# Four layers of a convolution-attention hybrid on one core: layer 2 attention with stationary values and weights in two fp32r parts, beside rewrites of layer 0, layer 1 and the short filter

## The chip, the cores and the metric

The program runs on one core of a Trainium2 chip. The metric is the device time of one execution in microseconds, the median of several. The core's engines are TensorE (PE), VectorE (DVE), ScalarE (ACT), GpSimd (POOL) and SyncE (SP, which issues the DMAs here); each takes its instructions in order and waits on semaphores.

## The reference, cut to what matters

```python
# x: [2, 128, 64, 64] f32; _gn, _ln_t: normalisation without learned parameters
x = x + L0(_gn(x))            # two 7x7 neighbourhood attentions, 4 heads, then a layer norm
x = x + L1(_gn(x))            # selective scan (Mamba), 256 inner channels, 16 states
t = tokens(x)                 # [2, 4096, 128]
t = t + L2_attn(_ln_t(t))     # causal attention, one head of 128
t = t + L2_ffn(_ln_t(t))      # mixture of 8 experts, top 2
t = t + L3_attn(_ln_t(t))     # causal attention, 8 heads of 16
t = t + L3_ffn(_ln_t(t))      # spectral filters over the sequence, and 3 short taps

# L0, one of two rounds, per query and head: 49 keys of its window
attn = softmax(q @ kw + bias); out = (attn @ vw) @ w_p.T + b_p

# L1, per channel d and state n
xc = silu(conv4(xin)); dt, B, C = split(xc @ x_proj_w.T)
delta = softplus(dt @ dt_proj_w.T + dt_proj_b)
h = exp(delta * A) * h + delta * B * xc          # along 4096 tokens
y = (sum_n h * C + xc * D) * silu(z); out = y @ out_proj_w.T

# L2_attn
attn = softmax(q @ k.T / sqrt(4096) + causal); out = attn @ v
```

## The kernel before, in words

The stages follow one another with barriers between them, and inside a stage the order of each engine is written out by hand; semaphore counts tie the engines together. The residual `X` stays in SBUF as 128 channels by 8192 tokens.

Layer 0 (`neighbourhood`, line 1818) runs twice over 64 tiles of 8x16 queries of both images' grids. For a tile, POOL copies its 330 keys and 128 queries into dense tiles (`take`, L1887 and L1888), PE projects them (L1920 to L1927), scores each of four heads (L1936), DVE adds the bias table and takes the lowest negated score (`lowest`, L2054), ACT takes the exponential and its sum (L1994), DVE inverts the sums of two heads at a time (L2060), POOL scales the 330 weights of each head by its inverse (`norm`, L1899), PE turns them (L1944), ACT and DVE copy the turned weights (L2000, L2066), PE weighs the values (L1954), ACT copies the mean (L2004), PE projects it back (L1964) and ACT adds it to the result (L2010). In one round of the loop the scores of tile t, the turns of t-1 and the weighing of t-2 are in flight.

Layer 1 (`selective_scan`, line 2148) runs over 8 chunks of 512 tokens for each of two images. A chunk has 32 units, 16 states times two halves of the channels. For a unit, ACT makes the decay exp(delta * a) in SBUF (L2341, a ring of 8), PE spreads the state's B row over 128 partitions (L2252) and ACT copies it (L2328), POOL multiplies it with delta * x to the drive (L2387), DVE scans (L2449), copies the last column as the state for the next chunk (L2455) and multiplies with the spread C row in PSUM (`weigh`, L2458), and PE sums over states by a product with the identity (L2277). Between the units, at slots of their own, the engines prepare the next chunk: projection, the four taps of the convolution on DVE (L2406, L2409), SiLU on ACT, the rows of dt, B and C, and the softplus in steps spread over ACT, DVE and POOL (L2365 to L2436). After its last unit a chunk is gated (L2472, L2476), projected out and added.

Layer 2 attention (`attention_l2`, line 987) projects q, k and v for an image (`project_qkv`, line 1035; q and k in two fp32r parts) and runs `causal_attention` (line 316) over 8 superblocks of 512 queries. Block (s, j) is 128 keys by those queries; an image has 144. PE computes every score twice, once for the maxima (queries on partitions, three fp32r products) and once for the weights (keys on partitions, L1019 and L1027); DVE reduces the maxima (L510), splits them into three bf16 parts that PE subtracts, ACT takes the exponential (L479), and PE weighs: the weights are stationary, 128 queries at a time, and the values with a column of ones move in f32 (L430), so the denominators come out as a 129th column. `add_attention` (line 556) turns the result and adds it to `X`.

The filters of layer 3 (`filters_l3`, line 1313) transform the filter's spectra in a block of their own (`filter_spectra`, line 1343), load and mix the matrices (`filter_inputs`, line 1391), and in `short_filter` (line 1492) turn the tokens, store them to DRAM and load them back regrouped, apply three taps and transform the signal, whose pieces are stored for `long_filter`.

## Time and profile before

| | us |
|---|---|
| median of 2 runs | 7794.77 (7790.28 to 7799.26) |
| profiled execution, its own time | 7789.9 |
| its span | 7788.1 |
| mean granted clock of TensorE | 0.888 of full speed |
| PE busy | 6335.8 (81%) |
| DVE busy | 5382.7 (69%) |
| ACT busy | 3543.7 (46%) |
| POOL busy | 2177.6 (28%) |

The span is what the profile covers of one execution; what the time has more lies around it. Busy time is the time in which an engine works on instructions; waits on semaphores are not in it. A matmul's end is modelled. The granted clock is the share of TensorE's full clock that the chip allowed it. "Idle before" a row is the time in which its engine stood still ahead of it, with the instruction that released it. All times are microseconds unless marked ns; L1899 is line 1899 of the kernel before.

### The profile page before, as it was taken

To read this page: it belongs to the slowest core of one execution; us is meant where nothing else is said; L and a number is where in the kernel's file an instruction comes from. 1 tells how busy PE (TensorE), PEld (TensorE's weight loads), DVE (VectorE), ACT (ScalarE), POOL (GpSimd) and SP (SyncE) were. 2 spreads that over 40 slices of the span, in tenths; PEclk is the share of its full clock that TensorE was granted. 3 is DMA by queue.
4 is the path that set the end of the run, shared out by engine and by line. 5 is a ranking of instruction groups with operands and counts; after the bars stand their busy time and mean duration, and the time that the engine had idled before them with its cause. 6 is when DMAs were issued, how large, how long until landed. Compare 5 with 4: busy or idle time off the path is not lost. (4 is left out here: it accounts for less than half of the span.)

```text
span 7788.1 us, 101699 instructions
## 1 busy us (share of the span) xinstructions
PE 6335.8 (81%) x31647; PEld 3603.5 (46%) x31647; DVE 5382.7 (69%) x10269; ACT 3543.7 (46%) x5996; POOL 2177.6 (28%) x1870
## 2 busy tenths in 40 slices
PE   5767746676667669999876999999997489999998
PEld 3545512222222226767432333333332148888886
DVE  5555558888888873233366788888885328888887
ACT  3656534434444441222202366666665235555554
POOL 5767715555555540000100000000000113233231
PEclk9999976777777779999888799999998689999999
DMA  1000000000000000000002100000001342222221
GB/s 41 2 8 2 2 9 1 0 0 0 0 0 0 0 1 1 1 1 1 4 0 90 34 23 23 23 22 20 22 13 59 98 106 56 57 50 57 55 57 46
DMA packets 150852, 191.52 MB, mean 25 GB/s; under 512 B 40604, under 2 KB 128260, under 8 KB 147716
## 3 DMA queue, kind: packets, MB, share of 16 engines
q1 hardware_dynamic: 150388, 185.78, 10.0%
q8 instruction: 237, 3.88, 0.2%
q14 instruction: 227, 1.86, 0.1%
HBM read 140.88 MB, written 44.30 MB: 24 GB/s over the span
## 5 line engine op out<-in xcount | busy, mean ns | idle before, releaser
L904 DVE TENSOR_REDUCE l3s_part_max<-l3s_max_ps 128x1 f32<-128x512 f32 (+3 forms) x2304 | 1350.3, 640 | 265.8 <-PE l3s_max_ps L826 192.9
L883 ACT ACTIVATE l3s_weights<-l3s_exp_ps 128x1024 f32<-128x1024 f32 (+3 forms) x1152 | 1036.3, 952 | 672.4 <-PE l3s_exp_ps L805 411.7
L2387 POOL TENSOR_TENSOR ss_drive<-ss_dx,ss_b_row 128x512 f32<-128x512 f32 x512 | 815.5, 1608 | 677.6 <-ACT ss_b_row L2328 378.5
L2449 DVE TENSOR_TENSOR_SCAN ss_h<-ss_decay,ss_state,ss_drive 128x512 f32<-128x512 f32 x512 | 883.6, 1728 | 169.3 <-ACT ss_decay L2341 130.2
L2277 PE MATMUL ss_y_ps<-ss_hc,ident 128*128 128x512 f32 x1024 | 775.1, 859 | 271.5 <-DVE ss_hc L2458 271.4
L1719 ACT ACTIVATE lf_w<-lf_w_ps 128x512 fp32r<-128x512 f32 x1024 | 653.5, 644 | 624.7 <-PE lf_w_ps L1660 601.4
L1752 DVE TENSOR_TENSOR lf_w<-lf_w_ps,lf_w 128x512 fp32r<-128x512 f32 x1024 | 700.0, 685 | 279.7 <-ACT lf_w L1719 279.3
L826 PE MATMUL l3s_max_ps<-l3s_k,l3s_q 48*128 48x512 f32 (+3 forms) x2304 | 746.4, 476 | 91.7 <-DVE l3s_part_max L904 35.9
L1660 PE MATMUL lf_w_ps<-lf_toep,lf_u 128*128 128x512 f32 x3072 | 757.3, 395 | 16.9 <-POOL lf_toep L1642 16.0
L1678 PE MATMUL lf_y_ps<-lf_w,stu_nk 128*128 128x512 f32 x3072 | 741.9, 390 | 0.0
L826 PEld LDWEIGHTS l3s_max_ps<-l3s_k,l3s_q 48*128 48x128 f32 x2304 | 324.3, 191 | 755.7 <-DVE l3s_part_max L904 636.5
L1660 PEld LDWEIGHTS lf_w_ps<-lf_toep,lf_u 128*128 128x128 f32 x3072 | 578.3, 188 | 153.2 <-issue 17.7
L1678 PEld LDWEIGHTS lf_y_ps<-lf_w,stu_nk 128*128 128x128 f32 x3072 | 576.6, 188 | 126.7
L1899 POOL TENSOR_SCALAR na_prob<-na_prob,na_recip 128x330 f32<-128x330 f32 x512 | 570.1, 1126 | 189.3 <-DVE na_recip L2060 189.3
L850 PE MATMUL l3s_out_ps<-l3s_weights,l_v_all 128*32 128x512 f32 (+3 forms) x4608 | 601.5, 585 | 0.0
L2328 ACT ACTIVATE ss_b_row<-ss_b_ps 128x512 f32<-128x512 f32 x260 | 154.5, 594 | 885.5 <-PE ss_b_ps L2252 657.3
L968 POOL TENSOR_TENSOR l3f_ctx<-l3f_ctx,l3f_inv 128x512 f32<-128x512 f32 x16 | 19.7, 1266 | 1861.2 <-DMA l3f_inv<-l_inv 1861.2
L2277 PEld LDWEIGHTS ss_y_ps<-ss_hc,ident 128*128 128x128 f32 x1024 | 250.4, 265 | 575.3 <-DVE ss_hc L2458 500.0
L1642 POOL TENSOR_TENSOR lf_toep<-stu_toep_raw,lf_toep 128x520 fp32r<-128x520 f32 x256 | 360.3, 1427 | 362.9 <-ACT lf_toep L1710 362.9
L510 DVE TENSOR_REDUCE l2s_part_max<-l2s_max_ps 128x1 f32<-128x512 f32 (+3 forms) x288 | 185.0, 647 | 389.6 <-PE l2s_max_ps L1019 342.1
L479 ACT ACTIVATE l2s_weights<-l2s_exp_ps 128x512 f32<-128x512 f32 (+3 forms) x288 | 161.9, 562 | 621.8 <-PE l2s_exp_ps L1027 466.8
L805 PE MATMUL l3s_exp_ps<-l3s_q,l3s_k 50*128 50x512 f32 (+3 forms) x2304 | 414.7, 407 | 3.7 <-ACT l3s_weights L883 2.7
(340 smaller groups left out, 10120.9 us busy)
## 6 DMA issues: line engine op xcount, KB each, us to landing
stu_toep_raw<-stu_spectra SPq DMA_DIRECT2D x256, 260.0 KB, 5.0
l_qk<-l3p_part SPq DMA_DIRECT2D x8, 2048.0 KB, 10.5
l3s_q<-l_qk SPq DMA_DIRECT2D x64, 128.0 KB
l3s_k<-l_qk SPq DMA_DIRECT2D x64, 128.0 KB
l_ctx<-l3s_out SPq DMA_DIRECT2D x256, 32.0 KB
stu_u_freq<-sf_u_hat SPq DMA_DIRECT2D x64, 128.0 KB, 2.4
lf_u_raw<-stu_u_freq SPq DMA_DIRECT2D x64, 128.0 KB, 5.5
X<-x SPq DMA_DIRECT2D x2, 2048.0 KB, 10.4
```

The costliest lines, as they stand in the source:

```text
L826: mm = pe.matmul(max_ps[:, g % M_RING, 0:width], q[p % 2][r:r + QROWS, (SB * s + t) * P:(SB * s + t + 1) * P], kk[p % 2][r:r + QROWS, ck * ...
L850: mm = pe.matmul(out_ps[r:r + 32, q0:CH], v_all[:, at:at + 32], weights[:, e % PW_RING, u, q0:CH], start=(j < 2), stop=(j >= SB * s + SB - ...
L883: act.activation(weights[:, e % PW_RING, :, q0:CH], exp_ps[:, e % E_RING, :, q0:CH], ACT.Exp, scale=scale)\
L904: dve.tensor_reduce(part_max[:, u, t, ck:ck + 1], max_ps[:, g % M_RING, 0:width], AX, ALU.max).then_inc(reduced, 1)
L1660: mm = pe.matmul(w_ps[:, n % WP, :], u[un][:, i, b, par, :], toep[tn][:, i, g, :, late:late + SUB * KG], start=(un + tn == 0), stop=(un == 1))
L1678: mm = pe.matmul(out, nk[nn][:, a, k0 + j, :], w[wn][:, G % WB, j, :, :, :].rearrange("p b x a -> p (b x a)"), start=(g == 0 and j == 0 an ...
L1719: act.activation(w[0][:, G % WB, :, b, :, par], w_of(n), ACT.Copy).then_inc(high, 1)
L1752: dve.tensor_tensor(w[1][:, G % WB, :, b, :, par], w_of(n), w[0][:, G % WB, :, b, :, par].bitcast(F32), ALU.subtract)\
L1899: pool.tensor_scalar(prob[:, g % PROB_RING, :], prob[:, g % PROB_RING, :], recip[:, t % RING, h:h + 1], None, ALU.mult).then_inc(normed, 1)
L2277: pe.matmul(y_ps[:, v % 2, :], k["ident"][:, :], hc[:, v % HC_RING, :], start=(v < 2), stop=(v >= UNITS - 2)).then_inc(S["summed"], 1)
L2387: pool.tensor_tensor(drive[:, s % U_RING, :], dx[:, ch.buf, half, :], b_row[:, n % B_RING, :], ALU.mult)\
L2449: dve.tensor_tensor_scan(h[:, s % H_RING, :], decay[:, s % A_RING, :], drive[:, s % U_RING, :], state[:, s:s + 1], ALU.mult, ALU.add).then ...
```

## The change

It touches layers 0, 1, 2 (attention) and the filters of layer 3 up to the long filter. The mixture of experts, layer 3 attention and `long_filter` issue the instructions that they issued before. The diff, cut to its core:

Layer 0. POOL's scaling of the weights goes. The unscaled weights are turned and weigh the values, and DVE scales the mean by the turned inverse; the ring of turned weights has two places, the mean's copy on ACT goes, the output bias is folded through the projection once (`shift`), and a tile's finish is one round later.

```diff
-            def norm(t, h):
-                g = t * NH0 + h
-                pool.wait_ge(inverted, t * 2 + h // 2 + 1)
-                pool.tensor_scalar(prob[:, g % PROB_RING, :], prob[:, g % PROB_RING, :], recip[:, t % RING, h:h + 1],
-                                   None, ALU.mult).then_inc(normed, 1)
...
+            def turn_inverse(t):
+                pe.wait_ge(inverted, t + 1)
...
+                pe.matmul(s_ps[:, 1, 384:CH], recip[:, t % RING, :, :].rearrange("p h d -> p (h d)"), k["ident"][:, :],
+                          start=True, stop=True, skip_group_check=True).then_inc(spread, 1)
...
-            for t in range(NT + 2):
+            for t in range(NT + 3):
                 if t < NT:
                     score(t)
...
+                if 3 <= t:
+                    finish(t - 3)
+                if 2 <= t < NT + 2:
+                    turn_inverse(t - 2)
+                    weigh(t - 2)
...
+            def invert(t):
+                dve.wait_ge(p_ready, (t + 1) * NH0)
+                need(dve, spread, t + 1 - RING)
+                dve.reciprocal(recip[:, t % RING, :, :], total[:, t % RING, :].unsqueeze(2).to_broadcast([P, NH0, D0]))\
...
+            def mean(t):
+                dve.wait_ge(spread, t + 1)
+                dve.tensor_copy(inv_t[:, :], s_ps[:, 1, 384:CH]).then_inc(spread_copied, 1)
...
+                dve.tensor_tensor(mean_t[:, t % RING, :], s_ps[:, 0, 384:CH], inv_t[:, :], ALU.mult).then_inc(mean_made, 1)
```

On DVE the program of a layer 0 tile read before, from the last head's `lowest` on (the ISA rows are `lowest`, L2054, and the read of its result; `na_recip` holds inverses, `na_qt` and `na_vt` the projected queries and values):

```order
L2054 ISA na_low 128x1
L2066 COPY na_prob_t<-na_t_ps 110x384
L2060 RECIPROCAL na_recip<-na_total 128x2
L2043 TENSOR_SCALAR na_qt<-na_qv_ps,na_bias 128x128
L2045 COPY na_vt<-na_qv_ps 110x384
L2066 COPY na_prob_t<-na_t_ps 110x384
L2060 RECIPROCAL na_recip<-na_total 128x2
```

and now:

```order
L1967 ISA na_low 128x1
L1987 COPY na_prob_t<-na_t_ps 110x384
L1973 RECIPROCAL na_recip<-na_total 128x128
L1956 TENSOR_SCALAR na_qt<-na_qv_ps,na_bias 128x128
L1958 COPY na_vt<-na_qv_ps 110x384
L1978 COPY na_inv_t<-na_s_ps 128x128
L1982 TENSOR_TENSOR na_mean_t<-na_s_ps,na_inv_t 128x128
L1987 COPY na_prob_t<-na_t_ps 110x384
```

The two small reciprocals became one over 128 columns (each head's inverse 32 times), and the copy of the turned inverse and the product that scales the mean stand ahead of the second copy of weights.

Layer 1. The decay goes to PSUM (a ring of 3) and the drive is made for both halves at once, from B rows that a DMA spreads: the rows are stored to DRAM and four loads of 1 MB each per chunk bring four states' rows to all partitions, in two buffers. The products with C and the sums over states go by states, too. The state is copied by ACT. The convolution's taps are folded into the projection, eight f32 matmuls on PE; SiLU goes through tanh; the softplus has its ReLU on ACT and its error on DVE. Rings are 3 (decay) and 2; the tail of a first chunk is worked off in the second.

```diff
-A_RING, U_RING, H_RING, HC_RING, B_RING = 8, 4, 4, 4, 4
+A_RING, U_RING, H_RING, HC_RING, B_RING, B_GROUP = 3, 2, 2, 2, 2, 4
+TAIL_AT = 12
...
+            def load(ch, group):
+                spread = bass.AP(tensor=rows_dram, offset=(ch.buf * NST + group * B_GROUP) * CH, ap=[[0, P], [1, B_GROUP * CH]])
+                sp.dma_start(b_row[:, group % B_RING, :, :].rearrange("p n t -> p (n t)"), spread)\
+                  .then_inc(b_loaded[group % B_RING], 16)
...
+            steps = [(10, parts_of_x), (14, tanh_of_z), (18, copy_rows), (20, magnitude), (22, log)]
...
+            def decay(ch, s):
...
+                act.activation(decay_ps[:, s % A_RING, :], delta[:, ch.buf, half, :], ACT.Exp, scale=a[:, half, n:n + 1])\
...
+            def keep(ch, n):
...
+                act.activation(state[:, n, :], h[:, n % H_RING, :, CH - 1], ACT.Copy).then_inc(S["kept"], 1)
...
+                    pool.tensor_tensor(drive[:, n % U_RING, :, :], dx[:, ch.buf, :, :], row, ALU.mult).then_inc(S["driven"], 1)
...
+            steps = [(12, make_x), (15, make_gate), (19, low_rows), (22, round_off), (23, log_error), (24, add_error), (25, make_delta)]
...
+            def scan(ch, n, half):
+                s = 2 * n + half
+                dve.wait_ge(S["decayed"], ch.unit(UNITS, s + 1))
+                dve.tensor_tensor_scan(h[:, n % H_RING, half, :], decay_ps[:, s % A_RING, :], drive[:, n % U_RING, half, :],
+                                       state[:, n, half:half + 1], ALU.mult, ALU.add).then_inc(S["scanned"], 1)
...
+                dve.tensor_tensor(hc[:, n % HC_RING, :, :], h[:, n % H_RING, :, :], row, ALU.mult).then_inc(S["weighed"], 1)
```

On DVE one unit of layer 1 with a tap of the convolution read before (the ISA rows are waits; the scan stands under the name of its form, `ss_hc` is the product with C):

```order
L2448 ISA
L2449 SCALAR_TENSOR_TENSOR ss_h<-ss_decay,ss_state,ss_drive 128x512
L2454 ISA
L2455 COPY ss_state<-ss_h 128x1
L2456 ISA
L2457 ISA
L2458 TENSOR_TENSOR ss_hc<-ss_h,ss_c_ps 128x512
L2408 ISA
L2409 SCALAR_TENSOR_TENSOR ss_conv<-ss_xin,mb_cols,ss_conv 128x512
```

and one state, two units, now:

```order
L2413 SCALAR_TENSOR_TENSOR ss_h<-ss_decay_ps,ss_state,ss_drive 128x512
L2412 ISA
L2413 SCALAR_TENSOR_TENSOR ss_h<-ss_decay_ps,ss_state,ss_drive 128x512
L2417 ISA
L2418 ISA
L2420 ISA
L2422 TENSOR_TENSOR ss_hc<-ss_h,ss_c_ps 128x1024
```

The state copies and the taps left DVE, the two products of a state are one of 1024 columns, and the scans read their decay from a tile in PSUM.

Layer 2. The values are stationary, in two fp32r parts, and the weights move in two parts: ACT takes the exponential twice (in f32 and rounded to fp32r), POOL subtracts to the low part, and PE weighs with three fp32r products of 512 columns. DVE sums the weights over blocks in PSUM, PE adds them over the keys once per superblock with a matrix of ones, and the quotient is made on DVE and added to `X` by POOL; `add_attention` is gone. The projection has two buffers and splits v as well.

```diff
+L2_MAX, L2_EXP, L2_W, L2_LAG = 2, 2, 4, 3
...
+                pe.wait_ge(high_made, g + 1)
+                pe.matmul(out, v[0][:, j, :], high[:, at, q0:CH], start=(j == 0), stop=False, skip_group_check=True)
+                pe.matmul(out, v[1][:, j, :], high[:, at, q0:CH], start=False, stop=False, skip_group_check=True)
+                pe.wait_ge(low_made, g + 1)
+                pe.matmul(out, v[0][:, j, :], low[:, at, q0:CH], start=False, stop=(j == SB * s + SB - 1), skip_group_check=True)\
...
+                act.activation(full[:, g % L2_W, q0:CH], exp_ps[:, place % L2_EXP, q0:CH], ACT.Exp, scale=scale).then_inc(weighted, 1)
+                act.activation(high[:, g % L2_W, q0:CH], exp_ps[:, place % L2_EXP, q0:CH], ACT.Exp, scale=scale).then_inc(high_made, 1)
...
+                    dve.tensor_tensor(acc_ps[:, q0:CH], acc_ps[:, q0:CH], part, ALU.add).then_inc(summed, 1)
...
+                dve.reciprocal(recip[:, :], den[:, :]).then_inc(inverted, 1)
...
-        ps = m.ps(f"{tag}_ps", [P, 4, CH])
+        ps = m.ps(f"{tag}_ps", [P, 2, 3, CH])
```

On PE some blocks near the end of a superblock read before (`l2s_out_ps` is the weighing, `l2s_exp_ps` the score for the weights, `l2s_max_ps` that for the maxima of the next superblock):

```order
L430 MATMUL l2s_out_ps<-l_v,l2s_weights 128x129 x4
L1019 MATMUL l2s_exp_ps<-l_q,l_k 128x384 x3
L1027 MATMUL l2s_exp_ps<-l_minus_max,l_ones 128x384
L414 MATMUL l2s_exp_ps<-causalT,ident 128x128
L1019 MATMUL l2s_max_ps<-l_k,l_q 128x512 x6
```

and now:

```order
L796 MATMUL l2s_exp_ps<-l_q,l_k 128x384 x3
L823 MATMUL l2s_exp_ps<-l_minus_max,l_ones 128x384
L825 MATMUL l2s_exp_ps<-causalT,ident 128x128
L796 MATMUL l2s_max_ps<-l_k,l_q 128x512 x6
L807 MATMUL l2s_max_ps<-causal,ident 128x128
L843 MATMUL l2s_out_ps<-l2s_high,l_v 128x512
L844 MATMUL l2s_out_ps<-l2s_high,l_v 128x512
L846 MATMUL l2s_out_ps<-l2s_low,l_v 128x512
```

Four f32 products of 129 columns (eight records in the trace) became three fp32r products of 512, and a block is weighed three blocks after its score instead of two.

Filters. The work of `filter_spectra` moves into the block of `filter_inputs`. In `short_filter` the tokens are picked with a stride while they are turned, so that they need no trip through DRAM; the transform is 32 matmuls of 512 columns against a table of 128 columns, in place of 128 records of half that height, and PE runs it ahead of the three taps.

```diff
-                sp.dma_start(u_time.ap()[b, j0:j0 + 4].rearrange("j r d -> r j d"), turned[:, g % UT, :, :]).then_inc(turned_stored[g % UT], 16)
...
+            for n in range(PIECES):
+                pe.wait_ge(copied, n // 2 + 1)
+                if n >= QB:
+                    pe.wait_ge(taken, n - QB + 1)
+                pe.matmul(f_ps[:, n % QB, :], table[:, n % 2, :], u_sub[:, n // 2, :, :].rearrange("p g d -> p (g d)"),
+                          start=True, stop=True).then_inc(transformed, 1)
             for g in range(NCH):
```

## Rows read from the trace of the kernel before

**Rows 1.** Stages by engine: span us, each engine's busy us (x instructions), granted clock, DMA share, GB/s.
```profile
50.00:968.00 918.00, 663.03 (x7168) 490.15 (x7168) 515.14 (x1828) 530.86 (x1665) 677.90 (x804) 0.97 0.04 4
1178.00:2865.00 1687.00, 1156.17 (x1905) 439.11 (x1905) 1436.26 (x1875) 702.98 (x1064) 928.33 (x564) 0.73 0.00 0
2954.00:3370.00 416.00, 405.07 (x2240) 294.28 (x2240) 124.23 (x252) 85.74 (x152) 0.00 (x0) 0.99 0.00 1
6078.00:6098.00 20.00, 13.96 (x16) 4.28 (x16) 2.75 (x4) 2.37 (x4) 0.00 (x0) 0.50 0.27 81
6340.00:7788.00 1448.00, 1416.67 (x6144) 1154.88 (x6144) 1204.53 (x2052) 785.68 (x1289) 419.90 (x319) 0.99 0.27 55
```

**Rows 2.** Timeline of a layer 0 tile: start us, us, engine, line, operation, [idle before <-releaser].
```profile
305.87 0.84 PE L1936 MATMUL na_s_ps<-na_kt,na_qt 32*128 32x330 f32 x8
...
306.95 2.21 POOL L1899 TENSOR_SCALAR na_prob<-na_prob,na_recip 128x330 f32<-128x330 f32 x2 [1.62 <-DVE na_recip L2060]
...
312.54 0.84 PE L1936 MATMUL na_s_ps<-na_kt,na_qt 32*128 32x330 f32 x8
```

**Rows 3.** Groups by line (shapes apart): busy us, mean ns of one, idle before, releasers.
```profile
L2449 DVE TENSOR_TENSOR_SCAN ss_h<-ss_decay,ss_state,ss_drive 128x512 f32<-128x512 f32 x512 | 883.6, 1728 | 169.3 <-ACT ss_decay L2341 130.2 <-POOL ss_drive L2387 37.1
...
L1899 POOL TENSOR_SCALAR na_prob<-na_prob,na_recip 128x330 f32<-128x330 f32 x512 | 570.1, 1126 | 189.3 <-DVE na_recip L2060 189.3
...
L2066 DVE COPY na_prob_t<-na_t_ps 110x384 f32<-110x384 f32 x256 | 142.0, 555 | 80.2 <-PE na_t_ps L1944 80.2
...
L2060 DVE RECIPROCAL na_recip<-na_total 128x2 f32<-128x2 f32 x256 | 42.5, 166 | 61.4 <-ACT na_prob L1994 61.2
```

**Rows 4.** Tile ss_h, layer 1: duration ns min/median/max, first and last start.
```profile
L2449 DVE TENSOR_TENSOR_SCAN ss_h<-ss_decay,ss_state,ss_drive x512: 1256/1591/2681, 1180.2 to 2850.3; 128x512 f32<-128x512 f32 x171
...
L2458 DVE TENSOR_TENSOR ss_hc<-ss_h,ss_c_ps x512: 668/672/681, 1184.6 to 2852.2; 128x512 f32<-128x512 f32 x171
```

**Rows 5.** Tile l3f_small, after layer 3 attention: the wide reciprocal.
```profile
L975 DVE RECIPROCAL l3f_small<-l3f_den x1: 3353/3353/3353, 5998.8 to 5998.8; 128x512 f32<-128x512 f32 x1
```

**Rows 6.** Tile ss_conv, layer 1: the taps of the convolution.
```profile
L2409 DVE SCALAR_TENSOR_TENSOR ss_conv<-ss_xin,mb_cols,ss_conv x108: 736/740/746, 1154.2 to 2793.1; 128x512 f32<-128x512 f32 x108
```

**Rows 7.** Tile ss_relu, layer 1: the sum with the rounding error.
```profile
L2433 DVE TENSOR_TENSOR ss_relu<-ss_relu,ss_err x36: 684/1052/1758, 1173.8 to 2840.5; 128x512 f32<-128x512 f32 x36
```

**Rows 8.** Timeline of POOL before the first drives of layer 1.
```profile
1176.37 2.34 POOL L2369 TENSOR_TENSOR ss_dx<-ss_delta,ss_xc 128x1024 f32<-128x1024 f32 x1 [2.61 <-DVE ss_delta L2436]
```

**Rows 9.** DMA issues from 6000 to 6345: operation, count, KB each, median us to landing.
```profile
sf_u_sub<-stu_u_time SPq DMA_DIRECT2D x4, 1024.0 KB, 9.5
...
l_inv<-l3f_small SPq DMA_DIRECT2D x1, 256.0 KB, 19.2
```

**Rows 10.** Timeline of a block of layer 2 attention.
```profile
3289.13 0.95 PE L1019 MATMUL l2s_exp_ps<-l_q,l_k 128*128 128x512 f32 x3
...
3290.32 1.16 PE L430 MATMUL l2s_out_ps<-l_v,l2s_weights 128*128 128x129 f32 x8
...
3290.43 0.60 ACT L479 ACTIVATE l2s_weights<-l2s_exp_ps 128x512 f32<-128x512 f32 x1 [1.51 <-PE l2s_exp_ps L1027]
...
3291.24 0.48 PE L1019 MATMUL l2s_exp_ps<-l_q,l_k 128*128 128x512 f32 x1
```

**Rows 11.** Timeline of the short filter and the long filter's start.
```profile
6241.97 1.28 ACT L1573 ACTIVATE sf_turned<-sf_t_ps 128x512 f32<-128x512 f32 x2 [12.10 <-DMA stu_u_time<-sf_turned]
...
6244.38 43.30 PE L1551 MATMUL sf_ps<-stu_xn,stu_mu 128*128 128x512 f32 x96
...
6319.61 11.85 SPq L1533 DMA_DIRECT2D stu_u_freq<-sf_u_hat  x17
...
6341.65 3.75 PE L1660 MATMUL lf_w_ps<-lf_toep,lf_u 128*128 128x512 f32 x8 [16.03 <-POOL lf_toep L1642]
```

**Rows 12.** Timeline of the projection of layer 2: PE at the start of a chunk.
```profile
2936.99 0.67 PE L1054 MATMUL l2p_ps<-l_xn,l_w 128*128 128x512 f32 x1 [1.21 <-DVE l_v L1075]
```

**Rows 13.** A stretch of layer 1, columns as in rows 1.
```profile
1200.00:1220.00 20.00, 14.79 (x18) 5.01 (x18) 20.00 (x25) 6.28 (x10) 7.75 (x6) 0.50 0.00 0
```

1125 lines of the change are left out of this document (540 added, 585 removed).

## The prediction

> **What bounds the kernel now.** I read the table by stage first, because 81% of TensorE over the whole span is a mean over stages with different limits. It shows four kinds of stage [rows 1]. Layer 0 (50 to 968 us) has no engine above 74%: POOL has 678 of 918 us, PE 663, DVE 515. The scan of layer 1 (1178 to 2865) is DVE's: 1436 of 1687 us, with PE at a granted clock of 0.73. Layer 2 attention (2954 to 3370, and once more for the second image) is PE's, 405 of 416 us at 0.99. The last stage, the long filter (6340 to 7788), is PE's as well, 1417 of 1448, and its code does not change; nor do the mixture of experts and the attention of layer 3. So only layers 0, 1, 2a and the start of the filters can move.
>
> Second, the order of time inside one layer 0 tile. The score of one tile starts at 305.87 and that of the next at 312.54, so a tile takes 6.67 us [rows 2]. POOL's first pair of normalisations starts at 306.95 after 1.62 us idle; the four take 4 x 1.126 = 4.5 us [rows 3], and the two copies of the next tile's windows and that wait fill the rest. PE and DVE wait for POOL's loop, not the other way round.
>
> Third, the groups by line. The scan has 512 instructions with a mean of 1728 ns, and before them DVE sat idle 169.3 us, 130.2 of it for ACT's decay [rows 3]. Its own spread is 1256 to 2681 ns, while the product with C, which reads one tile of PSUM, lies between 668 and 681 ns [rows 4]. The two share their engine and their surroundings (POOL makes drives in both); what differs is that all the long inputs of the scan lie in SBUF.
>
> **Layer 0.** Removed: POOL's four normalisations, ACT's copy of the mean. Added: one reciprocal over 128x128, one PE turn of it, a copy and a product of 128 columns on DVE. Without POOL, the next limits are DVE and PE. DVE's work before is 515.14 / 128 tiles = 4.02 us, PE's 663.03 / 128 = 5.18 [rows 1]. The reciprocal of 512 columns took 3.353 us [rows 5], so 128 columns are 0.84 if it goes by columns (estimate), and two old ones of 0.17 go: +0.5. The copy and the product are each below the 0.555 of the 384-column copy [rows 3]; I take 0.3 each. DVE 5.1, PE 5.18 + 0.2 = 5.4, whose ends are modelled and partly overlap. With a handover or so a tile I take 5.5. Bounds: 5.0 (PE's records overlap) and 6.1 (DVE waits for the spread inverse, the PE turn being queued behind finish). 128 x (6.67 - 5.5) = 150, less one more pipeline iteration in each of the two layers (10): **-140**, from -60 to -210.
>
> **Layer 1.** Per chunk of 512 tokens, 1687 / 16 = 105.4 us before, of which DVE works 89.8 and idles 15.7 [rows 1]. After, on DVE:
> - 32 scans with the decay read from PSUM: 32 x 1.26 (the shortest of before [rows 4]) = 40.3. Other end: unchanged, 1.73.
> - 16 products of 1024 instead of 32 of 512: at most 32 x 0.672 = 21.5 [rows 4].
> - The state copies go to ACT, the six taps and two first taps to PE (eight f32 matmuls).
> - Side work: two 1024-column operations for x and the gate at 2 x 0.740 each [rows 6], six halves of error, sum and delta at 0.68 [rows 7], the low rows and the rounding some 2.0, the end of the chunk four at 0.75: 12.
> Together 74. The idle time I keep at 15.7, which gives 89.7: fewer waits for decays (ACT has no B rows to copy), but a new one where ACT's magnitude, queued before the next decay, waits for DVE's low rows and PE's dt, and one at the end of each second chunk, where gate, tail and copy run in a row. POOL's drives grow to one of 1024 columns per state, 2.34 us alone [rows 8]: 16 + 1 of them are 40 us, well below the chunk. For PE, which is often at its lower clock level and now has eight f32 matmuls more to fit in, I add 3. That is 93; 16 x (105.4 - 93) = 198. Each of the two images starts with a store and a load of the B rows before its first drive, about one landing of 9.5 [rows 9]: -20. **-178**, from 0 to -330.
>
> The Trainium skill (SBUF — State Buffer, Who interferes with whom) says that a VectorE instruction with two SBUF inputs contends with a GpSimd instruction that reads SBUF, and one with a single SBUF input does not. The trace agrees for the product with C (668 to 681) and for the sum in relu, 684 to 1758 [rows 7], but the taps of the convolution with two SBUF inputs kept to 736 to 746 in 108 cases [rows 6]. By this rule the new side work of two inputs waits out a whole drive each time, which is a rival below.
>
> **Layer 2 attention.** A full block without a score for maxima runs from 3289.13 to 3291.24, 2.11 us, 0.92 of it the eight f32 records of the weighing (3290.32 to 3291.24) [rows 10]. Three fp32r matmuls of 512 columns replace them; in the long filter 6144 of them took 1416.67 us, 0.231 each [rows 1], so 0.69: -0.23. 144 blocks an image count as 132 full ones (the diagonal ones are narrower): 2 x 132 x 0.23 = -61. Against it: 16 f32 matmuls of the denominators at 0.9 (96 records in 43.30, two a matmul [rows 11]) = +14, and about 1 us at each of the 16 superblocks, because the split of the maxima is now queued on DVE between sums of weights: +16. The turn of the result at each image's end goes, a reciprocal of 3.353 [rows 5] and a product take its place: -4. The projection waits 1.21 us in each of its 16 chunks for DVE's copy [rows 12]; with two buffers that goes: -20. What covers ACT's second exp (2 x 0.60 [rows 10]), DVE's sum beside its maxima, and POOL's low part is PE's 1.9 a block. **-55**, from -100 to +60.
>
> **Filters.** The stage of its own for the spectra, 20 us [rows 1], moves beside the load of the matrices: -18. In the short filter the trip through DRAM goes, in which ACT stood still 12.10 us for stores [rows 11], and the transform comes before the matrices' 43.30 us. The transform is paced by SP's stores, 17 in 11.85 us, 0.70 each [rows 11]; 64 take 45, of which the last eight pieces' stores lie beside the matrices. Transposes 14 + about 34 + 43 from 6218 end near 6309, and some 11 us later the long filter starts, against 6341.65 [rows 11]: -22. **-40**, from -10 to -55.
>
> **Sum.** -140 - 178 - 55 - 40 = -413. The profiled execution took 7789.9 us (span 7788.1), so 7377; the median of the runs is 4.9 higher. I say 7380.
>
> **Rivals.**
> - Locks: each of the four two-input side operations of a chunk (x, error, sum, delta) waits out a drive of 2.34 [rows 8], 9.4 against the 5 or so that lie in the kept idle time and the +3. 16 x 4.4 = +70: 7450. For it the 1758 of the sum, against it the taps [rows 6, 7]. The skill's page named above states this rule.
> - The scan is not shortened, or PE is the bound of layer 1. If its 1.73 stays with the decay in PSUM: 32 x 0.47 = +15 a chunk, 7620. If PE stays at its lower level, 1.2 GHz, as from 1200 to 1220 (0.50, PE busy 14.79 of 20 [rows 13]): 49 f32 matmuls at 1.8 and 16 fp32r at 0.46 are 96 of work a chunk, about 107 with handovers: +224, 7600. Against both: the shortest scans, and PE's mean of 0.73 with as much to do.
> - Faster: PE's records of layer 0 overlap (5.2 a tile) and the idle time of layer 1 halves with the decays no longer late (83 a chunk): -38 - 160: 7180.
> - In layer 2 another engine takes PE's place: DVE with maximum, sum, copy and a reciprocal, or ACT with two exps whose score must wait. At 2.3 a block instead of 1.88: +111, 7490.
> - Slower: the drives wait for the B rows. A chunk now loads four broadcast tiles of 1 MB into two buffers; a buffer's turn is its load and the 14.8 us in which four states use it, and a chunk has two turns. At 9.5 us for 1 MB [rows 9] two turns are 49, hidden under 93. But 256 KB from DVE's tile took 19.2 [rows 9]; at that rate 1 MB is 77, the chunk 184, and the kernel 7790 - 235 + 16 x 79 = 8810. It gives back all that the other layers save from about 45 us a load (a chunk of 120).
>
> **How the numbers follow.** Forecast 0.52 (its own range 7290 to 7470), locks 0.12, scan or PE clock 0.14, faster 0.12, layer 2 0.06, loads 0.04. A range of 7200 to 7600 leaves out part of the faster case, some of the third and the loads. What a measurement of this kernel can tell from no change is 2%, 156 us, so below 7639 is faster: all of the forecast, locks, faster and layer 2 cases (0.82) and 0.09 of the third, 0.91. The rest of the third and loads between 25 and 45 us lie within 2%: 0.06. Slower: 0.03.
>
> **What would show it.** Score to score in layer 0 about 5.5 us with DVE or PE nearly full; scans with a mean below 1.35 us and a narrow spread; 93 us between the ends of chunks, 1490 for the stage; POOL not waiting for loads; in layer 2 blocks of 1.9 with PE still above 95%; the stretch from the end of layer 3 attention to the long filter's first matmul, 264 us (6078 to 6342), shrunk to about 224. Wrong if scans keep their 1.6, if DVE's idle time names the drive or PE, or if PE of layer 2 falls below 90%.

## The result, and the profile after

The changed kernel takes 7371.16 us (median of 2 runs, 7366.83 to 7375.5) against 7794.77 before: the ratio is 0.9457, with a 95% interval of 0.9416 to 0.9497. The forecast was 7380, faster. Its profiled execution has a span of 7373.7 and a mean granted clock of 0.905.

Because the stages follow one another, the two traces can be laid side by side from the first instruction of a stage to the first of the next (starts and ends of the instructions on the tiles named; differences are of the unrounded times):

| stretch | before | after | measured | predicted |
|---|---|---|---|---|
| layer 0, first score (`na_s_ps`) to the last addition to its result | 912.6 | 756.7 | -155.9 | -140 |
| from there to the end of layer 1's last output projection (it reads `ss_y`) | 1890.5 | 1719.1 | -171.4 | -178 |
| layer 2 attention with its projections (`l2p_ps` to the last addition to `X`) | 869.1 | 839.9 | -29.2 | -55 |
| end of layer 3 attention to the long filter (`l3f_mix_ps` to `lf_w_ps`) | 267.0 | 217.9 | -49.2 | -40 |
| layer 3 attention, code unchanged | 1782.4 | 1770.7 | -11.6 | 0 |
| all the rest, long filter included | | | +3 | 0 |

The stages of after, in the columns of [rows 1]:

```profile
55.00:812.00 757.00, 666.33 (x7416) 511.42 (x7416) 630.86 (x1955) 496.81 (x1537) 120.56 (x290) 0.98 0.05 5
1028.00:2531.00 1503.00, 1044.72 (x1851) 409.78 (x1851) 1120.69 (x952) 585.23 (x1058) 640.82 (x273) 0.78 0.13 47
2617.60:3012.00 394.40, 373.85 (x1552) 247.28 (x1552) 227.08 (x369) 150.87 (x296) 181.33 (x152) 0.97 0.00 1
5833.00:5927.00 94.00, 82.79 (x224) 39.23 (x224) 12.02 (x16) 32.83 (x56) 2.88 (x3) 0.94 0.43 94
5927.00:7373.00 1446.00, 1416.08 (x6144) 1154.43 (x6144) 1204.47 (x2052) 786.12 (x1289) 418.28 (x318) 0.99 0.27 55
```

These answer to the first, second, third and last of [rows 1]; the fourth here is the short filter. In layer 0 POOL, which had 678 of 918 us, is down to 121, and PE and DVE stand at 88% and 83% of the stretch: two engines are near their limit instead of one in the way of all. In layer 1 DVE's work fell from 1436 to 1121 us, but its share of the stretch fell too, from 85% to 75%. The third of [rows 1] reaches into the second image's projection; the attention of the first image alone was, before:

```profile
2954.00:3355.00 401.00, 393.77 (x2193) 287.48 (x2194) 117.31 (x241) 80.97 (x144) 0.00 (x0) 0.99 0.00 1
```

So in layer 2 PE works 374 of 394 us where it had 394 of 401: 20 us less work, and 13 us more waiting. The long filter is the same to 0.3 us.

Three groups by line of layer 1, and the new reciprocal of layer 0 (columns as in [rows 3]):

```profile
L2413 DVE TENSOR_TENSOR_SCAN ss_h<-ss_decay_ps,ss_state,ss_drive 128x512 f32<-128x512 f32 x512 | 639.0, 1272 | 222.3 <-ACT ss_decay_ps L2308 200.5 <-POOL ss_drive L2352 20.8
...
L2352 POOL TENSOR_TENSOR ss_drive<-ss_dx,ss_b_row 128x1024 f32<-128x1024 f32 x256 | 603.0, 2358 | 772.0 <-DVE ss_h L2413 770.8 <-POOL ss_dx L2339 0.8
...
L2422 DVE TENSOR_TENSOR ss_hc<-ss_h,ss_c_ps 128x1024 f32<-128x1024 f32 x256 | 312.5, 1221 | 103.0 <-DVE ss_h L2413 86.5 <-PE ss_y_ps L2247 9.5 <-PE ss_c_ps L2221 7.0
...
L1973 DVE RECIPROCAL na_recip<-na_total 128x128 f32<-128x128 f32 x128 | 120.7, 943 | 0.0
```

The scan's mean went from 1728 to 1272 ns, the forecast 1.26. POOL's drive of 1024 columns takes 2358 ns, the product with C 1221 for both halves where two halves took 1344. The 943 ns of the reciprocal stand against the 0.84 us that was estimated by columns from [rows 5].

The timeline of one tile of layer 0 after (columns as in [rows 2], to which its first and last row answer):

```profile
301.32 0.84 PE L1845 MATMUL na_s_ps<-na_kt,na_qt 32*128 32x330 f32 x8 [0.24 <-DVE na_mean_t L1982]
...
304.31 0.94 DVE L1973 RECIPROCAL na_recip<-na_total 128x128 f32<-128x128 f32 x1
...
306.11 0.29 DVE L1982 TENSOR_TENSOR na_mean_t<-na_s_ps,na_inv_t 128x128 f32<-128x128 f32 x1
...
306.66 0.56 PE L1845 MATMUL na_s_ps<-na_kt,na_qt 32*128 32x330 f32 x4 [0.24 <-DVE na_mean_t L1982]
```

Score to score is 5.34 us, from 6.67. The row to read is the last: PE's score waits for DVE's scaled mean, so it is now DVE's chain that ends last. The median over all tiles is 5.34 us as well, from 6.66.

### The profile page after: what moved, and what is told of

The parts are those of the page before. It is cut to its first block and busy times, and to the rows that moved or that the text cites. A ratio compares the mean times of both kernels' runs of the same rounds, so it can differ in the third digit from the quotient of the medians.

```text
span 7373.7 us, 96720 instructions
## 1 busy us (share of the span) xinstructions
PE 6172.5 (84%) x30519; PEld 3518.0 (48%) x30519; DVE 5401.8 (73%) x9730; ACT 3541.5 (48%) x6184; POOL 1695.8 (23%) x1370
## 5 line engine op out<-in xcount | busy, mean ns | idle before, releaser
L2413 DVE TENSOR_TENSOR_SCAN ss_h<-ss_decay_ps,ss_state,ss_drive 128x512 f32<-128x512 f32 x512 | 639.0, 1272 | 222.3 <-ACT ss_decay_ps L2308 200.5
L2352 POOL TENSOR_TENSOR ss_drive<-ss_dx,ss_b_row 128x1024 f32<-128x1024 f32 x256 | 603.0, 2358 | 772.0 <-DVE ss_h L2413 770.8
L2247 PE MATMUL ss_y_ps<-ss_hc,ident 128*128 128x512 f32 x1024 | 651.5, 771 | 0.0
L2221 PE MATMUL ss_c_ps<-mb_dbl,mb_pick 104*128 104x512 f32 x258 | 173.0, 670 | 384.7 <-DVE ss_hc L2422 384.4
L2308 ACT ACTIVATE ss_decay_ps<-ss_delta,mb_a 128x512 f32<-128x512 f32 x512 | 345.7, 687 | 283.0 <-DVE ss_h L2413 281.1
L904 POOL TENSOR_TENSOR l2s_low<-l2s_full,l2s_high 128x512 fp32r<-128x512 f32 (+3 forms) x288 | 342.9, 1192 | 457.9 <-ACT l2s_high L877 418.9
L1913 ACT ACTIVATE na_prob<-na_neg,na_low 128x330 f32<-128x330 f32 x512 | 287.7, 563 | 208.7 <-DVE na_low L1967 208.7
L2422 DVE TENSOR_TENSOR ss_hc<-ss_h,ss_c_ps 128x1024 f32<-128x1024 f32 x256 | 312.5, 1221 | 103.0 <-DVE ss_h L2413 86.5
```

The lines of the kernel that those rows point to most:

```text
L2247: mm = pe.matmul(y_ps[:, half, :], k["ident"][:, :], hc[:, n % HC_RING, half, :], start=(n == 0), stop=(n == NST - 1), skip_group_check=True)
L2352: pool.tensor_tensor(drive[:, n % U_RING, :, :], dx[:, ch.buf, :, :], row, ALU.mult).then_inc(S["driven"], 1)
L2413: dve.tensor_tensor_scan(h[:, n % H_RING, half, :], decay_ps[:, s % A_RING, :], drive[:, n % U_RING, half, :], state[:, n, half:half + 1], ...
```

## The experiments

Eleven kernels ran. Each is the changed kernel with the edit shown, unless it says otherwise, and its median stands against 7371.

### Layer 1: why the scans became short

```diff
-        g_ps, decay_ps = m.ps("ss_g_ps", [P, NHF, CH]), m.ps("ss_decay_ps", [P, A_RING, CH])
+        g_ps, decay_ps = m.ps("ss_g_ps", [P, NHF, CH]), m.sb("ss_decay", [P, A_RING, CH])
...
+        mag, ln1 = tanh_x, half_x
```

> The changed kernel with one edit in layer 1: the decay is written to SBUF again (the same ring of 3; two scratch tiles share memory with dead ones to make room). Theory, the scan's length comes from POOL reading SBUF while a scan with two long SBUF inputs runs: scans go from a mean of 1.27 us to 1.6 or more, their longest above 2.3, POOL's drives above 2.36, and the time from 7371 to 7500 to 7620. Rival, the scan became short because POOL issues half as many drives and no other work: scans stay at 1.27 to 1.35 and the time within 20 us of 7371.

Measured: 7490.39, +119. The scan's group by line, and its row in the view of its tile (min/median/max), of this kernel:

```profile
L2414 DVE TENSOR_TENSOR_SCAN ss_h<-ss_decay,ss_state,ss_drive 128x512 f32<-128x512 f32 x512 | 796.6, 1584 | 180.8 <-ACT ss_decay L2309 159.0 <-POOL ss_drive L2353 20.9
```

```profile
L2414 DVE TENSOR_TENSOR_SCAN ss_h<-ss_decay,ss_state,ss_drive x512: 1250/1276/3302, 1029.6 to 2629.1; 128x512 f32<-128x512 f32 x171
```

The mean is 1584 instead of 1272 and the longest 3302, which is one undisturbed scan of 1276 and 2.03 us more, most of one of POOL's drives of 2.36. The median stays at 1276: more than half of the scans meet no drive. Laying the starts of the scans over POOL's instructions in the traces shows the rest. Here 186 of the 512 scans start while POOL works, and they take 1283 to 3302; the other 326 take 1250 to 1286. In the changed kernel 192 scans start while POOL works, and none takes more than 1285. The rival falls; it is where the decay lies that shortens the scans. One part of the expectation was not met: POOL's drives did not get longer (2338 to 2378, median 2359). By the rule of the Trainium skill that the prediction cited (SBUF — State Buffer, Who interferes with whom), a scan with two inputs in SBUF waits while POOL reads and one with a single input does not; the 3302 here and the 1285 at most of the changed kernel agree.

### Layer 1: what DVE still waits for

The changed kernel's DVE works 70.0 us a chunk (1120.69 / 16) and idles 23.9. Its waits in the scan stage (engine and line, what it waited for, us in total, times, longest):

```profile
DVE ss_h L2413 <- ACT ss_decay_ps L2308: 200.5, 90, 6.6
DVE ss_hc L2422 <- DVE ss_h L2413: 86.5, 216, 0.8
DVE ss_y L2428 <- PE ss_y_ps L2247: 34.9, 8, 4.5
DVE ss_h L2413 <- POOL ss_drive L2352: 20.8, 10, 5.6
```

Two kinds stand out. The first is a late decay, 200.5 us; a timeline of one place where it is long shows why:

```profile
1628.48 1.28 DVE L2413 TENSOR_TENSOR_SCAN ss_h<-ss_decay_ps,ss_state,ss_drive 128x512 f32<-128x512 f32 x1
...
1630.61 0.69 ACT L2291 ACTIVATE ss_mag<-ss_g_ps,mb_cols 128x512 f32<-128x512 f32 x1 [5.46 <-PE ss_g_ps L2213]
...
1635.13 0.68 ACT L2308 ACTIVATE ss_decay_ps<-ss_delta,mb_a 128x512 f32<-128x512 f32 x1
...
1635.14 1.28 DVE L2413 TENSOR_TENSOR_SCAN ss_h<-ss_decay_ps,ss_state,ss_drive 128x512 f32<-128x512 f32 x1 [5.38 <-ACT ss_decay_ps L2308]
...
1636.82 1.22 DVE L2422 TENSOR_TENSOR ss_hc<-ss_h,ss_c_ps 128x1024 f32<-128x1024 f32 x1 [0.39 <-DVE ss_h L2413]
```

At 1628.48 DVE begins a scan; ACT has stood for 5.46 us before its magnitude L2291, which waits for PE's dt, which waits for DVE's low rows; only then do the magnitudes, the exponential and at 1635.13 the next decay come, and DVE has lost 5.38 us. The second kind is in the last row: 0.39 us between a scan's end and the product that reads it, 86.5 in total. Before, another unit's scan lay in between.

```diff
-            steps = [(10, parts_of_x), (14, tanh_of_z), (18, copy_rows), (20, magnitude), (22, log)]
+            steps = [(12, parts_of_x), (16, tanh_of_z), (20, copy_rows), (23, magnitude), (25, log)]
...
-            steps = [(12, make_x), (15, make_gate), (19, low_rows), (22, round_off), (23, log_error), (24, add_error), (25, make_delta)]
+            steps = [(12, make_x), (16, make_gate), (20, low_rows), (24, round_off), (25, log_error), (26, add_error), (27, make_delta)]
...
-            steps += [(12, project_z(0)), (13, project_z(1)), (17, project_rows), (19, project_dt)]
+            steps += [(12, project_z(0)), (13, project_z(1)), (18, project_rows), (20, project_dt)]
```

> The changed kernel with ACT's preparation of the next chunk two to three slots later (12, 16, 20, 23, 25 instead of 10, 14, 18, 20, 22), and DVE's and PE's with it. Theory, DVE's 200.5 us of waiting for decays comes from ACT standing in its queue ahead of a decay, above all with the magnitude at slot 20, which waits for DVE's low rows and PE's dt: DVE's waits for decays fall to 60 to 120 us and the time by 60 to 130, to about 7280. Rival, the decays are late because their ring has only three places: the waits stay at 170 or more and the time within 25 us of 7371; or the softplus is now late for the next chunk, and the chunk gets longer.

Measured: 7247.98 (4 runs, 7243.58 to 7256.34), -123; against the kernel before 0.9306 (0.929 to 0.9321). Its scan stage (columns as in [rows 1]) and DVE's waits:

```profile
1025.00:2400.00 1375.00, 962.59 (x1851) 377.69 (x1851) 1103.37 (x952) 588.61 (x1059) 639.65 (x272) 0.85 0.14 51
...
DVE ss_hc L2422 <- DVE ss_h L2413: 86.8, 224, 0.8
DVE ss_h L2413 <- ACT ss_decay_ps L2308: 68.5, 14, 6.0
DVE mb_dbl L2380 <- ACT ss_rows L2286: 15.6, 9, 3.1
```

The waits for decays fell from 200.5 to 68.5 with the same ring of three, so the ring was not the cause; the wait for the rows grew from 3.1 to 15.6. Of the edits tried alone this gave the most.

```diff
                     scan(ch, n, 0)
+                    if n:
+                        weigh(ch, n - 1)
                     run(steps, rnd, 2 * n)
                     scan(ch, n, 1)
...
-                    weigh(ch, n)
                     run(steps, rnd, 2 * n + 1)
+                weigh(ch, NST - 1)
...
-                    if ch.u == 1 and n == TAIL_AT + NHF:
+                    if ch.u == 1 and n == TAIL_AT + NHF + 1:
                         tail(ch.before())
```

> The changed kernel with the product with C of state n put behind the first scan of state n+1 instead of right behind its own second scan (ACT's copy of the tail one state later, because it would block otherwise). Theory, DVE waits about 0.39 us for the end of its own scan before each product, 86.5 us over the stage, and nothing hides it: these waits vanish and the scan stage loses 60 to 95 us (7371 to about 7290). Rival, DVE runs ahead into the next wait for ACT's decay: the waits for decays grow by what the self-waits lose, and the time stays within 20 us of 7371.

Measured: 7309.03 (4 runs, 7304.19 to 7316.51), -62. The waits of this kernel:

```profile
DVE ss_h L2413 <- ACT ss_decay_ps L2308: 263.0, 86, 5.7
DVE ss_h L2413 <- POOL ss_drive L2352: 20.8, 10, 5.5
```

Both were right in part: the self-waits fall from 86.5 to 6.3 and the time is at the near end of what the theory said, but the waits for decays rose from 200.5 to 263.0, as the rival had it.

```diff
+                sp.dma_start(b_row[:, group % B_RING, :, :].rearrange("p n t -> p (n t)"), spread).then_inc(b_once, 16)
+                sp.wait_ge(b_once, ch.b * (16 * 2 * LOADS) + ch.i * (64 * PER) + (16 * PER * 2 * ch.u + 16 * (group + 1)))
                 sp.dma_start(b_row[:, group % B_RING, :, :].rearrange("p n t -> p (n t)"), spread)\
```

> The changed kernel with each of layer 1's 1 MB loads of B rows issued twice, the second after the first has landed, so that a load takes twice its 4.6 us and SP stands between them. Theory, the loads are hidden, since a buffer has about 15 us for one: the time stays within 15 us of 7371, with at most some 10 us more at the two starts, and POOL still waits for DVE's scans and not for loads. Rival, drives wait for loads: 4 us for each of 68 loads, 150 to 270 us more.

Measured: 7377.78 (2 runs), +7. The loads in the scan stage of this kernel:

```profile
ss_b_row<-ss_rows_dram SPq DMA_DIRECT2D x132, 1024.0 KB, 4.6
```

132 loads of 1 MB in the stage, twice as many, with the same landing of 4.6 us, and the same waits on DVE and POOL as before the edit to 0.4 us. The loads are hidden with room to spare.

### Layer 0

```diff
-                dve.reciprocal(recip[:, t % RING, :, :], total[:, t % RING, :].unsqueeze(2).to_broadcast([P, NH0, D0]))\
-                   .then_inc(inverted, 1)
+                dve.reciprocal(recip_s[:, t % RING, :], total[:, t % RING, :]).then_inc(inv_s, 1)
...
+            def widen(t):
+                pool.wait_ge(inv_s, t + 1)
+                need(pool, spread, t + 1 - RING)
+                pool.tensor_copy(recip[:, t % RING, :, :], recip_s[:, t % RING, :].unsqueeze(2).to_broadcast([P, NH0, D0]))\
+                    .then_inc(inverted, 1)
```

> The changed kernel with layer 0's reciprocal over 128x4 on DVE, and the spreading to 128 columns by the idle POOL. Theory, after POOL's norms have gone DVE's chain sets the tile of 5.33 us (score waits for DVE's mean of the tile two before): DVE loses 0.77 us a tile and the tile goes to 4.8 to 5.1, layer 0 from 757 to 700 to 730 us, the time to about 7320. Rival, PE with 666 of 757 us is the bound already: the tile stays at 5.2 or more and the time within 20 us of 7371; or POOL's step is late and the tile gets longer.

Measured: 7332.95 (4 runs, 7332.15 to 7338.01), -38. Layer 0 of this kernel:

```profile
55.00:766.00 711.00, 656.73 (x7416) 506.76 (x7416) 536.98 (x1955) 496.67 (x1537) 163.14 (x418) 0.98 0.06 5
```

DVE lost 94 us of work, the stage 46 (757 to 711), and PE, with unchanged work, is at 92%. The steady tile (the median over all tiles) goes from 5.34 to 5.06 us. So DVE's chain did set the tile, and PE stands right behind it.

The next one is the kernel before with one edit: two of the four norms go from POOL to DVE.

```diff
                     for h in range(2, NH0):
+                        g = t * NH0 + h
+                        dve.tensor_scalar(prob[:, g % PROB_RING, :], prob[:, g % PROB_RING, :], recip[:, t % RING, h:h + 1],
+                                          None, ALU.mult).then_inc(normed_v, 1)
```

> The kernel before with one edit in layer 0: DVE scales the weights of two of the four heads, POOL of the other two. Theory, POOL's loop of 6.67 us a tile is the bound of layer 0: with two norms fewer (2.2 us) the tile goes to 5.4 to 5.9, set by DVE and PE, and the time falls by 90 to 150 from 7790. Rival, the latency of the chain over the engines sets the tile: it stays above 6.3, and the time falls by less than 50.

Measured: 7658.43 (2 runs), -136 from the 7794.63 of the kernel before, measured beside it; 0.9827 (0.9807 to 0.9846), less than 2% and well clear of the noise. Its layer 0:

```profile
55.00:840.00 785.00, 644.31 (x7158) 482.84 (x7158) 625.22 (x2082) 515.36 (x1665) 412.40 (x546) 0.98 0.05 5
```

785 us instead of 913. Over 128 tiles that is 6.1 us, start-ups included, where it was 7.1 before. The steady tile is 5.72, from 6.66. POOL's loop was what held the tile, as [rows 2] had been read.

### Layer 2 attention

What the weighing costs PE in one image, its instructions alone (columns as in [rows 1]), before:

```profile
2954.00:3345.60 391.60, 145.38 (x1056) 133.51 (x1056) 0.99 0.00 1
```

and after:

```profile
2617.00:3007.00 390.00, 121.53 (x432) 75.74 (x432) 4.84 (x7) 0.97 0.00 1
```

23.9 us less an image, not the 30.5 of the forecast. And even that is too much: these busy times hold modelled ends that overlap the next instruction. Counted from the start of each weighing matmul to the start of PE's next instruction, idle time left out, the weighing of the image takes 113.8 us before and 102.0 after, 11.8 less. PE's longest wait there after (in the same view before it was 2.0 us):

```profile
PE l2s_turn_ps L815 <- DVE l2s_parts L936: 10.7, 8, 4.2
```

```diff
-                pe.matmul(out, v[1][:, j, :], high[:, at, q0:CH], start=False, stop=False, skip_group_check=True)
                 pe.wait_ge(low_made, g + 1)
-                pe.matmul(out, v[0][:, j, :], low[:, at, q0:CH], start=False, stop=(j == SB * s + SB - 1), skip_group_check=True)\
+                pe.matmul(out, v[1][:, j, :], high[:, at, q0:CH], start=False, stop=(j == SB * s + SB - 1), skip_group_check=True)\
```

> The changed kernel without the third product of each block of layer 2 attention: the low part of the weights is made but not multiplied, so that part of the sum is left out. Theory, PE's work is the bound of a block, and one fp32r product of 512 columns costs 0.23 us: 264 full blocks give -55 to -61 of the 7371. Rival, ACT's two exps, POOL's low part or DVE's sums hold the block: less than 20.

Measured: 7325.51 (2 runs), -46; in the trace the two images lose 20.1 and 23.5. At 0.231 the 132 full products of an image are 30.5, so two thirds of what was taken from PE was gained in one image and three quarters in the other: PE is the bound of most of the stage, but not of all of it. Neither expectation is met in full.

```diff
+                    if s + 1 < NSB and j == blocks - 2:
+                        split_max(s + 1)
                     if j:
                         accumulate(s, j - 1)
```

> The changed kernel with one edit in layer 2 attention: DVE splits the maxima of the next superblock as soon as they are complete, two blocks before the end of a superblock, instead of after the sum of the last but one block. Theory, PE's turn waits 10.7 us an image for that split because it is queued behind sums of weights: both images together lose 15 to 22 us. Rival, the wait is only moved, to the score that needs the placed maxima or to sums that are now late: within 6 us of 7371.

Measured: 7372.33 (4 runs, 7368.07 to 7387.5), no change. PE's wait:

```profile
PE l2s_turn_ps L815 <- DVE l2s_parts L936: 7.3, 3, 4.2
```

It fell from 10.7 to 7.3 us an image, 4.2 of which is the first one, which nothing can hide; the attention got 4.4 us shorter for both images together, and that is below what the time can show. The theory had the place right and the price wrong.

### A faster version, and two that were not

> The changed kernel with three edits together: layer 1's side work later (measured alone 7248), its product with C one scan later (alone 7309) and layer 0's small reciprocal (alone 7333), against 7371. Theory, the layer 0 part adds in full (-38) and the two of layer 1 add in full as well, since the decay waits that took back a third of the product's gain are gone: -123 - 90 - 38, about 7120. Rival, the waits for decays come back as DVE speeds up and PE, which is then near 70% busy, is late: 7160 to 7210.

Measured: 7119.67 (4 runs, 7116.41 to 7127.16); against the kernel before 0.9138 (0.9122 to 0.9153). Together the edits give 251 us, a little more than their 223 alone: the scans' stretch, first to last start, goes 1489.4, 1362.7 (later side work), 1272.7 (both). DVE's waits of this kernel:

```profile
DVE mb_dbl L2389 <- ACT ss_rows L2295: 55.6, 17, 3.3
DVE ss_h L2422 <- POOL ss_drive L2361: 52.6, 26, 5.6
DVE ss_h L2422 <- ACT ss_decay_ps L2317: 46.2, 22, 5.9
```

> The three edits together (7120) with two more: layer 1's low rows at slot 22 and the steps behind them one or two slots later (softplus on ACT at 25 and 27), because DVE now waits 55.6 us for ACT's rows at slot 20, and the early split in layer 2. Theory: the wait for the rows goes, and 30 to 55 us with it, 7065 to 7095. Rival, the softplus now ends so late that POOL's delta times x stands ahead of the last drives, and DVE waits for drives (52.6 us in the kernel with three edits) by as much more: 7105 to 7140.

Against the three edits, beside the early split shown above:

```diff
-            steps += [(12, project_z(0)), (13, project_z(1)), (18, project_rows), (20, project_dt)]
+            steps += [(12, project_z(0)), (13, project_z(1)), (18, project_rows), (22, project_dt)]
...
-            steps = [(12, parts_of_x), (16, tanh_of_z), (20, copy_rows), (23, magnitude), (25, log)]
+            steps = [(12, parts_of_x), (16, tanh_of_z), (20, copy_rows), (25, magnitude), (27, log)]
...
-            steps = [(12, make_x), (16, make_gate), (20, low_rows), (24, round_off), (25, log_error), (26, add_error), (27, make_delta)]
+            steps = [(12, make_x), (16, make_gate), (22, low_rows), (25, round_off), (26, log_error), (27, add_error), (28, make_delta)]
```

Measured: 7222.34 (5 runs, 7215.19 to 7233.86), 103 slower than three edits, further than the rival said. The early split alone had changed nothing, so the slots did it. Its waits:

```profile
DVE ss_h L2422 <- ACT ss_decay_ps L2317: 91.1, 22, 5.7
DVE ss_h L2422 <- POOL ss_drive L2361: 89.2, 26, 5.5
DVE ss_err L2395 <- ACT ss_em L2303: 57.5, 17, 4.7
```

The wait for rows is gone and one as long for the softplus's exponential stands in its place; the waits for decays doubled and those for drives grew by 37.

> The three edits together (7120) with the steps between layer 1's x and its rows one or two slots earlier (DVE's x at 11 and gate at 14, PE's rows at 16, ACT at 11, 15 and 19), the softplus left where it was. Theory, the 55.6 us that DVE waits at slot 20 for ACT's rows come from a chain that starts late: the wait goes to below 20 us and the time to 7075 to 7100. Rival, the earlier gate now waits for ACT's tanh, or ACT stands before a decay again: 7110 to 7160.

Against the three edits:

```diff
-            steps += [(12, project_z(0)), (13, project_z(1)), (18, project_rows), (20, project_dt)]
+            steps += [(11, project_z(0)), (12, project_z(1)), (16, project_rows), (20, project_dt)]
...
-            steps = [(12, parts_of_x), (16, tanh_of_z), (20, copy_rows), (23, magnitude), (25, log)]
+            steps = [(11, parts_of_x), (15, tanh_of_z), (19, copy_rows), (23, magnitude), (25, log)]
...
-            steps = [(12, make_x), (16, make_gate), (20, low_rows), (24, round_off), (25, log_error), (26, add_error), (27, make_delta)]
+            steps = [(11, make_x), (14, make_gate), (20, low_rows), (24, round_off), (25, log_error), (26, add_error), (27, make_delta)]
```

Measured: 7229.93 (4 runs, 7222.53 to 7237.92), slower too:

```profile
DVE ss_h L2422 <- ACT ss_decay_ps L2317: 127.0, 38, 6.3
DVE ss_xc L2379 <- ACT ss_half_x L2282: 31.1, 17, 10.7
DVE ss_gate L2384 <- ACT ss_tanh_z L2289: 31.0, 17, 3.2
```

Here ACT again stands before a decay (127.0 from 46.2), and x and the gate wait 31 us each for ACT. The x takes longer besides, see the rule on ports below. In the one step tried to either side of the three edits the slots are worse; the 7119.67 is the best found.

## Why the prediction was right, and where its steps were off

**The sum.** The span fell by 414.4 us where 413 had been added up. That this is so close is luck: the four terms were off by -16, +7, +26 and -9, and layer 3 attention, whose code did not change, happened to be 12 shorter.

**Layer 0** (-140, measured -155.9). The step that POOL's loop is the bound held: norms_shared shows it alone. The tile came out at 5.34 instead of 5.5. The reading of what is late next, DVE and PE close together, held as well: with 0.73 us a tile taken from DVE's work the steady tile goes from 5.34 to 5.06, and PE is at 92%.

**Layer 1** (-178, measured -171.4). The sum came out right by two terms that were off against each other, which is luck. DVE's work is 70.0 us a chunk, 4 less than the 74: the product of 1024 columns costs 1.221 instead of at most 1.344, and the side work was bounded from above. The idle time is 23.9 instead of 15.7 + 3. The 3 were put down to PE at its lower clock, and that was the wrong cause: side_work_later takes 123 us away by moving the side steps of ACT, DVE and PE to later slots, with the same matmuls, and PE's granted clock rises with it, 0.78 to 0.85. The wait at ACT's magnitude had been named, but counted as part of the old idle time; and the wait of DVE for its own scan, 86.5 us or 5.4 a chunk, was not seen at all. It could have been read from the order of DVE's instructions: the product stands right behind the scan that it reads.

**The rule on ports.** The core of the term, scans of 1.26 us with the decay in PSUM, was exact (1.272), and decay_in_sbuf gives 119 us of it back. The rival that all four two-input side operations wait out a drive was false in its size. Rows of such operations (min/median/max), three of after and the x of rows_earlier:

```profile
L2390 DVE TENSOR_TENSOR ss_err<-ss_em,ss_err x18: 1225/1989/1992, 1019.3 to 2495.3; 128x1024 f32<-128x1024 f32 x18
L2370 DVE SCALAR_TENSOR_TENSOR ss_xc<-ss_tanh_x,ss_half_x x18: 1199/1199/1226, 1006.2 to 2463.6; 128x1024 f32<-128x1024 f32 x18
L2432 DVE SCALAR_TENSOR_TENSOR ss_y<-ss_y,ss_gate x32: 678/684/1762, 1115.5 to 2527.3; 128x512 f32<-128x512 f32 x32
L2379 DVE SCALAR_TENSOR_TENSOR ss_xc<-ss_tanh_x,ss_half_x x18: 1225/2234/2244, 958.6 to 2313.3; 128x1024 f32<-128x1024 f32 x18
```

What decides is whether the operation starts while POOL works, and the starts in the traces tell. After, the error's difference and the sum in delta start inside a drive in 16 of 18 cases each, and the product of y with the gate in 8 of 32. These take what is left of the drive and then 1.08 us more (0.55 for the 512 columns of y): 1984 to 1992, 1626 to 1992 and 1756 to 1762. The x and the sum with relu start inside a drive in none of 18 cases, and they are never prolonged (1192 to 1226). In rows_earlier, where the slots differ, x starts inside a drive in 16 of 18 cases and takes 2233 to 2244. So the rival had a whole drive where it is the rest of one, and only where one is met: error and delta cost 1.3 us a chunk and y 0.5, against the 9.4 of the rival.

The prediction took the taps of before [rows 6] as a case against the rule of the Trainium skill that it cited. They are none: of the 108, 60 meet no instruction of POOL and 48 began before the drive that they meet. In layer 1 of before, after, decay_in_sbuf and rows_earlier every scan and side operation with two inputs in SBUF that started while POOL worked took at least what was left of POOL's instruction and 0.54 us (512 columns) or 1.07 (1024, and the scan) more, in each of the forms scan, tensor_tensor and scalar_tensor_tensor. The rule on two inputs agrees with all of them. Its other half, that a single SBUF input keeps clear, does not hold as the prediction put it, for every operation: the first taps of before (tensor_scalar, L2406, one input) take 474 to 486 ns when they meet no drive, and 789 to 1492 in the 18 cases of 36 that started inside one.

**Layer 2** (-55, measured -29.2). The projection's -20 came out as -18.4. The attention gave 10.8 instead of 35. The step that failed is the price of the weighing: 0.92 us was read from the start of one instruction to the start of the next in a single block [rows 10], 0.69 was put against it, and the difference stood for all. Counted in the same way over both images, idle time left out, the weighing takes 227.6 us before and 204.0 after: -24 instead of -61. Over the 264 full blocks of the forecast that is 0.86 and 0.77 a block. The scores for the weights, 864 of the same matmuls, went from 236.6 to 222.9, and these -14 had not been foreseen; why they got cheaper was not tried. The denominators cost 8.5, not 14. The added superblock stalls were well sized: 10.7 - 2.0 us an image, 17 for both against the 16. The turn of the result at each image's end had 14.3 (11.1 of work, 3.2 idle), and in its place PE stands idle for 13.8 behind the last denominators, so that the -4 was not gained. In all, PE's work in the two images fell by 40.0 us and its idle time grew by 29.2.

**Filters** (-40, measured -49.2). The merged stage gave 19.4 of the forecast 18. The short filter gave 29.8 instead of 22: the transform took 31 us instead of the 45 that SP's stores had been reckoned at. It has twice as many places in SBUF for its results (8 for 4); that these made the difference is likely and was not tried.

**The rivals.** Locks: true in kind, false in size, see the rule on ports. That the scan is not shortened: refuted by its 1272. That PE's clock is the bound of layer 1: refuted, since the stage gets 126 us shorter with the same matmuls. Slower by the loads: refuted, 4.6 us a load, less than half of the 9.5 taken, and loads_twice finds them hidden. That another engine bounds layer 2: in part, as low_part_not_weighed shows.

**What stays open.** Layer 3 attention, whose code is the same in all kernels, took 1770.7 to 1791.2 us over the thirteen traces at hand, in no relation to the edits. The -11.6 of the table is of that size and is not a gain of the change. Of the 23.9 us of idle time a chunk, the four rows of waits above are 21.4; for the waits at a chunk's last sums (34.9 in all) and for drives (20.8) no edit was tried.

## What to carry to other kernels

Where an instruction of one engine gets longer beside the work of another, look at where its long inputs lie before looking at how many instructions there are: one input in PSUM was worth 119 us here. Look at where each case starts, too: a row whose minimum, median and maximum agree may only mean that the two never met. When the bound engine's work has shrunk, its queue neighbours decide: read for each of its waits what else stood in the releaser's queue ahead of the awaited instruction, and move that by a few slots; it was worth 123 us, and one or two slots further in either direction lost 100. And price an instruction over all its cases, from start to next start, not by one block of a timeline.

## What the runs showed of the hardware that had not been expected

A DVE instruction that reads the result of the DVE instruction right before it, tied by a semaphore, as a rule started 0.39 us after that one's end, 216 times in the scan stage; with one other scan in between 16 such waits were left. A scan with two inputs in SBUF that started inside a drive took up to 3302 ns, and other DVE operations with two inputs in SBUF were prolonged in the same way, those of the scalar_tensor_tensor form too (up to 1762 for 684, and 2244 for 1199); those that began before the drive or met none were not (736 to 746 before, 1199 to 1226 after). And a stage without any edit varies by 20 us from one kernel's trace to another's.
